# A graph network's kernel: the edge part's row-by-constant terms as a product on TensorE, and an x tile held longer in the dense part

**Profile.** How to read it: one execution, slowest core, us unless ns; L and a number is a source line. 1 busy time by engine, 2 the same in 40 slices (tenths; PEclk the granted TensorE clock), 3 DMA queues, 4 the chain that set the end, 5 groups by cost and what they waited for, 6 DMA issues and landing times. The chain is left out here.

```text
span 5563.8 us, 112548 instructions
## 1 busy us (share of the span) xinstructions
PE 4288.7 (77%) x26353; PEld 3692.4 (66%) x26353; DVE 3655.8 (66%) x10835; ACT 2967.7 (53%) x10502; POOL 3403.5 (61%) x3486
## 2 busy tenths in 40 slices
PE   5777878888888888888886766668777668665877
PEld 5777777777788888788885655545655554554466
DVE  5666666676667777777774656645755774888466
ACT  2555555555656666666663753346665556333632
POOL 3777777666664455445553545557866656776677
PEclk7998898999999999999997875579999989888998
DMA  2444443233323333333332422245555656555633
GB/s 71 124 116 125 121 117 121 106 111 109 110 106 113 114 114 116 116 114 117 116 113 99 106 66 81 80 119 168 147 149 177 167 154 192 153 160 152 183 104 89
DMA packets 577674, 683.25 MB, mean 123 GB/s; under 512 B 66856, under 2 KB 439867, under 8 KB 577430
## 3 DMA queue, kind: packets, MB, share of 16 engines
q1 hardware_dynamic: 516438, 537.87, 28.7%
q0 software_dynamic: 61120, 144.14, 11.2%
HBM read 254.30 MB, written 428.31 MB: 123 GB/s over the span
## 5 line engine op out<-in xcount | busy, mean ns | idle before, releaser
L1245 PE MATMUL AB<-CR,M 128*128 128x256 f32 (+1 forms) x2000 | 689.3, 430 | 479.1 <-ACT CR L1324 473.5
L672 ACT ACTIVATE square<-U 128x256 f32<-128x256 f32 x1600 | 652.6, 410 | 413.7 <-DVE U L738 388.2
L842 POOL TENSOR_TENSOR WO<-U,S 128x512 f32<-128x512 f32 x400 | 416.3, 1044 | 737.8 <-DVE S L769 637.4
L1245 PEld LDWEIGHTS AB<-CR,M 128*128 128x128 f32 x2000 | 357.0, 212 | 710.2 <-ACT CR L1324 690.4
L721 DVE TENSOR_TENSOR LO<-TB,HI 128x512 fp32r<-128x512 f32 x800 | 551.2, 689 | 412.5 <-ACT HI L657 409.0
L657 ACT CAST HI<-TB 128x512 fp32r<-128x512 f32 x800 | 465.6, 582 | 668.6 <-PE TB L132 656.8
L1240 PE MATMUL AB<-GA,SM 128*128 128x256 f32 (+1 forms) x2000 | 648.0, 410 | 192.6 <-DMA GA<-table_w,src_row 88.6
L1169 POOL DMA_INDIRECT GA<-table_w,src_row x600 | 589.3, 982 | 240.1 <-issue 142.0
L125 PE MATMUL MB<-nw_hi,LO 128*128 128x256 f32 x2400 | 693.2, 289 | 0.0
L125 PE MATMUL MB<-nw_lo,HI 128*128 128x256 f32 x2400 | 692.2, 288 | 0.0
L125 PE MATMUL MB<-nw_hi,HI 128*128 128x256 f32 x2400 | 689.6, 287 | 0.0
(11 more groups left out here) (295 smaller groups left out, 13178.0 us busy)
## 6 DMA issues: line engine op xcount, KB each, us to landing
table_w<-WO SPq DMA_DIRECT2D x400, 256.0 KB, 2.0
table_w<-ZT SPq DMA_DIRECT2D x300, 256.0 KB, 2.6
B<-table_w SPq DMA_DIRECT2D x300, 256.0 KB, 4.8
table_w<-WE SPq DMA_DIRECT2D x200, 256.0 KB, 2.0
table_ws<-WS SPq DMA_DIRECT2D x200, 256.0 KB, 2.0
table_x<-xt SPq DMA_DIRECT2D x200, 132.0 KB, 1.7
table_sx<-XS SPq DMA_DIRECT2D x200, 132.0 KB, 1.7
xt<-in_x_dram SPq DMA_DIRECT2D x200, 128.0 KB, 2.2
```

The lines of the kernel that those rows point to most:

```text
L672: sq = nc.scalar.activation(square[l][:, g, :], of, ACT.Square, scale=SHRINK_OF[s], accum_out=norm2[l][:, g:g + 1])
L842: nc.gpsimd.tensor_tensor(to[:, :, :], of[:, :, :], S[l][:, :].unsqueeze(2).to_broadcast([P, G, H]), ALU.mult).then_inc(w_done[l], 1)
L1245: nc.tensor.matmul(AB[p][:, g, 0:w], M0[p][:, g, :], CR[1 - g][:, 0:w], start=False, stop=True).then_inc(summed, 1)
```

**Old kernel.**

| | before |
|---|---|
| time, median of three | 5,555.6 us |
| the profiled execution's own time | 5,565.35 us |
| span of the profiled execution | 5,563.8 us |
| TensorE matmul busy | 4,288.7 us (77%) |
| VectorE busy | 3,655.8 us (66%) |
| GpSimd busy | 3,403.5 us (61%) |
| ScalarE busy | 2,967.7 us (53%) |
| granted TensorE clock, mean | 0.893 |

**Task.**

```python
def conv(x, W, b):                       # src, dst, dinv: 12,500 edges among 50,000 nodes
    h = x @ W
    agg = segment_sum(h[src] * (dinv[src] * dinv[dst])[:, None], dst, num_segments=50000)
    return agg + (dinv * dinv)[:, None] * h + b

def l2norm(x):
    return x / maximum(sqrt(sum(x * x, axis=-1, keepdims=True)), 1e-12)

def f(z):
    return conv(l2norm(conv(z, Wf1, bf1)), Wf2, bf2) + z

dinv = rsqrt(segment_sum(ones, dst) + 1.0)
z = l2norm(conv(x, W1, b1))              # x 50000 x 128, W1 128 x 256, Wf1 and Wf2 256 x 256
k1 = f(z); k2 = f(z + 0.5 * k1); k3 = f(z + 0.5 * k2); k4 = f(z + k3)
z = z + (k1 + 2 * k2 + 2 * k3 + k4) / 6
y = x + conv(z, W2, b2)                  # W2 256 x 128
out = (y - mean(y)) / sqrt(var(y) + 1e-5)
```

**Change tried.** In the dense part the scaled copy of x (XS, table sx) and the sum of x and a constant row (XK) are no longer made by GpSimd: the scale of a row is kept in a spare column of its x row, the constant row goes into the bias product, and the x tile is held until step 5 and loaded anew behind it. The normalised output and its store come one slot later. In the edge part, round 1 gathers from x and takes the row's scale into SM. The terms with constant rows (k and h, e and bf1) are no longer made by GpSimd: round 2 builds a table of nine rows of coefficients per 128 edges (row_dram) and a matrix of constant rows (spread), and rounds 3, 5, 7 and 9 load the coefficients of a unit (RW) and add one more product for each group of 128 edges. The first of the base's terms is a plain scaling by VectorE in round 3 and one by ScalarE in rounds 5 and 7; in round 7 an addition moves from VectorE to GpSimd; M0 is made by GpSimd instead of ScalarE in rounds 1, 3, 5 and 7. In every round the loads stand ahead of the stores in SyncE's queue. The core of the diff, moved to the left:

```diff
...
-W_OF = {"x": XW, "sx": XW, "w1": H, "w2": H, "w3": H, "ws": H}
-tables = {name: nc.dram_tensor(f"table_{name}", (T_ROWS - (E_PAD if w < H else 0), w), fp32).ap() for name, w in W_OF.items()}
+W_OF = {"x": XW, "w1": H, "w2": H, "w3": H, "ws": H}
+tables = {name: nc.dram_tensor(f"table_{name}", (T_ROWS, w), fp32).ap() for name, w in W_OF.items()}
+row_dram = nc.dram_tensor("row_dram", (E_PAD // P, 9, P), fp32).ap()
...
-bias_p = sb("bias_p", [P, G, 2, D], fp32r, dense)
+bias_p = sb("bias_p", [P, 2, G, D], fp32r, dense)
...
+        for n, (of, to) in enumerate(((b1_bc, bias_y), (g1_bc, bias_r), (prod[:, 2, :], bias_d), (kb_bc[:, 0, :], bias_p),
+                                       (h_bc, bias_p))):
+            w = D if n >= 3 else H
             for g in range(G):
-                to_g = to[:, 1, g, :] if n == 3 else to[:, g, :]
+                to_g = to[:, n - 3, g, :] if n >= 3 else to[:, g, :]
...
+    S0 = [xt[:, l, :, D + 1] for l in range(LANES)]
...
             if s == 0:
-                wait_apart(sp, x_in[l], count(n, 16, 16))
-                store(tables["x"], n, l, xt[:, l], t0_out, 2, 0)
-
-        def results(i, k):
-            if slot(i, k) is None:
-                return
-            s, l, n = slot(i, k)
-            if s == 0:
-                wait_apart(sp, xs_done[l], count(n, 2, 1))
-                store(tables["sx"], n, l, XS[l][:, :, :], t0_out, 2, 1)
-                following = (n[0], n[1] + 1) if not isinstance(n[0], int) else (n[0] + 1, 0)
-                if not isinstance(n[0], int) or following[0] < ITERS:
-                    wait_apart(sp, t0_out[l], count(n, 32, 32))
-                    wait_apart(sp, transposed[l], count(n, 5, 1))
-                    sp.wait_ge(xs_done[l], count(n, 2, 2))
-                    sp.dma_start(xt[:, l, :, 0:D], by_row(x, following, l)).then_inc(x_in[l], 16)
+                wait_apart(sp, s_done[l], count(n, 10, 2))
+                store(tables["x"], n, l, xt[:, l], t0_out, 1, 0)
...
+        def following(i, k):
+            if slot(i, k) is None:
+                return
+            s, l, n = slot(i, k)
+            if s == 5:
+                after = (n[0], n[1] + 1) if not isinstance(n[0], int) else (n[0] + 1, 0)
+                if not isinstance(n[0], int) or after[0] < ITERS:
+                    wait_apart(sp, t0_out[l], count(n, 16, 16))
+                    wait_apart(sp, res_done[l], count(n, 2, 1))
+                    sp.dma_start(xt[:, l, :, 0:D], by_row(x, after, l)).then_inc(x_in[l], 16)
...
         def position(i, k):
-            inputs(i, k)
+            following(i, k - 2)
             results(i, k - 3)
-            outputs(i, k - 4)
+            outputs(i, k - 5)
...
-            normalised(i, k - 3)
+            normalised(i, k - 4)
...
-                        in1=XK[l][:, g, :], op0=ALU.mult, op1=ALU.add)
+                        in1=xt[:, l, g, 0:D], op0=ALU.mult, op1=ALU.add)
...
-            if s == 0:
-                pool.wait_ge(s_done[l], count(n, 10, 2))
-                wait_apart(pool, t0_out[l], count(n, 32, 0))
-                nc.gpsimd.tensor_tensor(XS[l][:, :, :], xt[:, l], S0[l][:, :].unsqueeze(2).to_broadcast([P, G, XW]),
-                                        ALU.mult).then_inc(xs_done[l], 1)
-            elif s < 4:
+            if 1 <= s < 4:
...
-            if s == 0:
-                pool.wait_ge(x_in[l], count(n, 16, 16))
-                wait(pool, res_done[l], count(n, 2, 0))
-                nc.gpsimd.tensor_tensor(XK[l][:, :, :], xt[:, l, :, 0:D], kb_bc[:, :, :].to_broadcast([P, G, D]),
-                                        ALU.add).then_inc(xs_done[l], 1)
-            elif s == 2:
...
+    spread = [sb(f"spread{n}", [P, D if n == 3 else H], fp32r, c) for n in range(4)]
+    RW = [sb(f"RW{p}", [P, G, P], fp32r, c) for p in range(2)]
...
-    B1_L, B2_L = [1, 3, 5, 7, 9], [5, 7]
-    GATHERED = ("x", "sx", "w1", "w1", "w2", "w2", "w3", "w3", "ws", "ws")
-    STORED = ("sx", "w1", "w1", "w2", "w2", "w3", "w3", "ws", "ws")
-    BASES = 5
+    B1_L, B2_L, ROW_L = [1, 3, 5, 7, 9], [5, 7], [3, 5, 7, 9]
+    GATHERED = ("x", "x", "w1", "w1", "w2", "w2", "w3", "w3", "ws", "ws")
+    STORED = ("x", "w1", "w1", "w2", "w2", "w3", "w3", "ws", "ws")
+    POOL_ROW_L = [1, 3, 5, 7]
+    DRIFT_OF = (11.0 / 3.0, 14.0 / 3.0, 4.0)
+    ROW_PARTS = [{0: (2 * n, 0), 1: (2 * n, 0), 2: (2 * n + 1, 0), 3: (2 * n + 1, 0), 6: (2 * n, 1), 7: (2 * n + 1, 1)}
+                 for n in range(3)] + [{0: (6, 0), 1: (6, 0), 4: (7, 0), 5: (7, 0), 6: (6, 1), 8: (7, 1)}]
...
+            def row_table():
+                sp.wait_ge(rows_kept, 2)
+                for of, r0, r1 in ((EH[1], 0, 4), (EL[1], 4, 6)):
+                    sp.dma_start(row_dram[:, r0:r1, :], of[0:ET, 0:(r1 - r0) // 2].bitcast(fp32)
+                                 .rearrange("t b g r -> t (b g) r")).then_inc(rows_out, 16)
+                for m, of in enumerate((EH[1][0:ET, 0, 0, :], EH[1][0:ET, 1, 0, :], EL[1][0:ET, 0, 0, :])):
+                    sp.dma_start(row_dram[:, 6 + m, :], of.bitcast(fp32)).then_inc(rows_out, 16)
+                sp.wait_ge(parts_done, 24)
+                sp.wait_ge(zeroed, 6)
+                for n, parts in enumerate(ROW_PARTS):
+                    w_ = D if n == 3 else H
+                    for row, (of, part) in parts.items():
+                        sp.dma_start(spread[n][row:row + 1, 0:w_].bitcast(fp32), PART[of][0:1, part, 0:w_].bitcast(fp32)).then_inc(parts_in, 16)
...
+                if s in ROW_L:
+                    sp.dma_start(RW[p][0:9].bitcast(fp32), row_dram[bass.ds(u * G, G)].rearrange("g c j -> c g j")).then_inc(rw_in[p], 16)
...
-                    first = SLOT_ROW0 + (E_PAD if s in HOP_L else 0)
+                    first = SLOT_ROW0 + (E_PAD if s % 2 == 0 else 0)
...
                 if s == 1:
-                    sp.wait_ge(rt_done, u * 4 + 4)
+                    sp.wait_ge(ri_done, u + 1)
                 elif s == 7:
                     sp.wait_ge(ztil, u + (s * UNITS + 1))
                 elif s in B1_L:
...
                 for p in range(2):
-                    stores(i * 2 + p, p)
                     read(i * 2 + p)
                     loads(i * 2 + (p + 2), p)
+                    stores(i * 2 + p, p)
+            if s == 2:
+                row_table()
...
+            table_ = tables[GATHERED[s]][0:SLOT_ROW0 + (2 if s % 2 else 1) * E_PAD, :]
+            rows_ = src_row2 if s % 2 else src_row
...
-            def residual(u, p):
-                wait_apart(pool, col_kept, u + (UNITS + 1))
-                wait_apart(pool, ri_done, u - 1)
-                nc.gpsimd.tensor_tensor(RT[p], over_units(k_bc[:, :], D), over_row(a1, u, D), ALU.mult).then_inc(rt_done, 1)
-                nc.gpsimd.tensor_tensor(RH[p], over_units(h_bc[:, :], D), over_row(beta, u, D), ALU.mult).then_inc(rt_done, 1)
-                wait_apart(pool, rt_done, u * 4 + 2)
-                wait_apart(pool, b1_in[p], landed(B1_L, s, u, p))
-                nc.gpsimd.tensor_tensor(RT[p], RT[p], RI[p], ALU.add).then_inc(rt_done, 1)
-                wait_apart(pool, rt_done, u * 4 + 3)
-                nc.gpsimd.tensor_tensor(RT[p], RT[p], RH[p], ALU.add).then_inc(rt_done, 1)
-
-            def drift(u, p):
-                wait_apart(pool, coefficients, 4)
-                wait_apart(pool, e_early, u + (PROD_L.index(s) * UNITS - 1))
-                nc.gpsimd.tensor_tensor(B4[p][:, :, :], over_units(e_bc[:, :], H), over_row((a1, a1_2, a1_4)[k], u, H),
-                                        ALU.mult).then_inc(dr_done, 1)
-                wait_apart(pool, dr_done, u * 2 + (2 * k * UNITS + 1))
-                nc.gpsimd.tensor_tensor(B4[p][:, :, :], B4[p][:, :, :], over_units((bf1_bc, f2_bc, f4_bc)[k][:, :], H),
-                                        ALU.subtract).then_inc(dr_done, 1)
+            def continued(u, p):
+                wait(pool, summed, (u + s * UNITS) * 2 - 2)
+                nc.gpsimd.tensor_scalar(M0[p][0:1, :, :].rearrange("a g p -> a (g p)"), seg_bc[0:1, u * (G * P):(u + 1) * (G * P)],
+                                        0.0, None, ALU.is_equal).then_inc(goes_on, 1)

             def directions(u, p):
                 wait_apart(pool, b1_in[p], landed(B1_L, s, u, p))
                 wait_apart(pool, b2_in[p], landed(B2_L, s, u, p))
                 nc.gpsimd.tensor_tensor(B2[p][:, :, :], B1[p][:, :, :], B2[p][:, :, :], ALU.add).then_inc(x_done, 1)
+                wait_apart(pool, x_done, u + 1)
+                wait_apart(pool, b3_in[p], landed([7], s, u, p))
+                nc.gpsimd.tensor_tensor(B2[p][:, :, :], B2[p][:, :, :], B3[p][:, :, :], ALU.add).then_inc(ws_added, 1)

...
-                if s == 1 and there(1):
-                    residual(u + 1, o)
-                if s in BASE_L and there(1):
-                    drift(u + 1, o)
+                if s in POOL_ROW_L and there(4):
+                    continued(u + 4, p)
+                if s == 2 and 10 <= u < 16:
```

(186 more changed lines are left out.)

22 lines of the change are left out of this document (5 added, 17 removed).

**Outcome.** Change in run time: -2.3%.

The changed kernel took 5,428.1 us (median of four runs, 5,418.5 to 5,431.5) against 5,552.2 us before: a ratio of 0.977, with a 95% interval of 0.975 to 0.979, or about 124 us less. The profiled execution took 5,429.06 us, with a span of 5,427.2 us, 136.6 us less than the profiled one of before.

A forecast was written before the change was run, and what follows sets the result against it. The prediction took a dense part (about 3,050 us, mostly limited by TensorE) and an edge part (about 2,500 us) held by unit loops. Terms: 70 + 20 + 105 + 60 - 20 = 235 us, so 5,320 us; predicted 5,330 us, between 5,190 and 5,490.

The forecast's parts named there:

- 70 us on a GpSimd that has less to do: Dense part: two whole-tile operations per tile and a ninth of the stores leave GpSimd; half of 140 us, 70 us, is gained.
- 20 us on the later output: Dense part, where TensorE is the limit: the later output spares ScalarE a wait, worth perhaps 20 us.
- 140 us hang on a crowded GpSimd: Dense part, while GpSimd places slot rows: 16.7 against 14.1 us a tile over some 55 tiles, 140 us.
- a unit of 256 edges takes 8.1 us: Round 1: load and additions lie in the loop; additions go, the load moves ahead of the stores; 6 us expected, 105 us less.
- 0.6 us a unit less, 60 us in all: Rounds 3 and 5: GpSimd and VectorE work goes, a TensorE product comes; 0.6 us a unit, 60 us gained.
- eats what VectorE gains, for nothing in sum: Round 7: ScalarE's scaling waits for a late load, ahead of the second carry copy, cancelling VectorE's gain; nothing.
- the way to a slower kernel: ScalarE's load wait holds carries in rounds 5 and 7 by 3 us over 100 units, no dense gain; near 5,690 us; slower 0.09.
- a product of 0.6 us per unit comes on TensorE: Rounds 3, 5 and 7: the work added on TensorE while GpSimd's 1.04 us per unit goes.
- Round 2's 20 us for the table: Round 2: building the row table costs 20 us, subtracted in the sum.

**Why the prediction was right in its sign and range, and where its sum was wrong.**

The forecast was 5,330 us (its terms add up to 5,320), 222 us less than before; the measured time is 5,428.1 us, about 124 us less. The main cause of the gain is the later output in the dense part, with the shorter loop of round 1: with the output put back one slot the kernel took 5,516.1 us, 88 us more, and round 1 went from 429 to 327 us. Nearly half of the expected gain did not show, because in rounds 5 and 7 two engines now wait for loads that are issued late: the two rounds took 824 us where the forecast had 723. With these loads issued earlier, the stores a unit later, and no work added or taken, the two rounds took 616 us and the kernel 5,211.3 us. That the total fell into the range is in part luck, as the dense part came near its forecast for another reason.

**Dense part: the sum near by luck, the reason wrong.** The forecast put 70 us on a GpSimd that has less to do while it also places slot rows, and 20 us on the later output; between the profiled executions the dense part is 114 us shorter. The step that failed is "140 us hang on a crowded GpSimd", of which it counted half. With two operations of the same sizes put back on GpSimd, whose results nothing reads, the dense part ended 7.5 us later (runs with the same dense part differ by up to 10 us). With the output one slot earlier it ended 94 us later, which leaves 19 us for GpSimd's relief, its results that VectorE waited for and the removed store together. (That store was one of seven for each tile, and about an eleventh of the stored bytes, not a ninth.) The ten iterations with slot rows went from 81.8 to 77.9 us each, 39 us of the 114; those behind them run at 67 to 69 us, and what still slows the first ten was not tested. How one wait of ScalarE costs that much, the timeline of the kernel before shows (start, duration, operation, idle time and what ended it), with the clock of the 10 us around it behind:

```profile
2089.77 0.88 ACT L694 ACTIVATE Y<-R,shift,SL 128x128 f32<-128x128 f32 x2 [0.77 <-DVE shift L805]
2090.55 0.35 ACT L655 CAST XH<-TB 128x256 fp32r<-128x256 f32 x1
2090.93 0.42 DVE L718 TENSOR_TENSOR XL<-TB,XH 128x256 fp32r<-128x256 f32 x1 [0.47 <-ACT XH L655]
2091.41 0.80 PE L608 MATMUL MB<-bias_y,ones_of 128*128 128x512 f32 x1 [1.32 <-DVE XL L718]
```

```profile
2090.00:2100.00 10.00, 8.68 (x59) 8.30 (x59) 6.69 (x25) 6.20 (x22) 4.35 (x4) 0.83 0.40 145
```

ScalarE waits 0.77 us for the shift and then normalises for 0.88 us, with the next x tile's high part behind it in its order; VectorE's low part waits for that, and TensorE for the low part, 1.32 us. In this stretch the granted clock falls from 2.4 to 1.2 GHz. Between 2,000 and 2,700 us before the change TensorE waits for 1.32 us 21 times, and never longer; all seven stretches at the low clock begin within 2.2 us of the end of such a wait, and no fall follows so soon on the other 14. One slot later the shift is there: ScalarE waits 0.0 us, TensorE waits 18.4 instead of 46.3 us for the low part in those 700 us and never longer than 1.0 us, and the clock stays at 2.4 GHz. An iteration there takes 67.2 us instead of 68.7 us. How much of this is the waits themselves and how much the clock was not separated. The Trainium skill, in "TensorE: Matmul & The Clock Gate", section "HAM oscillation — how this bites in real kernels", tells of a loop whose waits for data, longer ones than these, make the matmuls behind them run at the low clock; the trace agrees in kind, with waits of 1.32 us. The x tile that now arrives only behind its last use did no harm: TensorE waits for it 2 us between 300 and 900 us, and not at all between 1,000 and 1,600 us.

**Round 1: right.** Said was that a unit of 256 edges takes 8.1 us because a load and GpSimd's two additions lie in the loop, and that it would take 6 us, 105 us less in 50 units; it takes 6.5 us, 102 us less. With the stores put back ahead of the loads there, the round took 356 us: 29 us are the queue's order. The other 73 us are what remains, and were not tested by themselves; By the timeline GpSimd's two additions are the largest work that left the loop: they took 1.4 us a unit, and VectorE had waited 150 us behind them in all. What ends the loop now is the landing of the residual's store: VectorE waits 86.7 us for it.

**Round 3: right in size; round 5: wrong in its sign.** For both the forecast had 0.6 us a unit less, 60 us in all, since GpSimd's work on the constant rows and, in round 5, an operation of VectorE go and a product of 0.6 us comes. Round 3 took 32 us less; no run took its parts one by one. Round 5 took 14 us more. The step that failed is that it was summed like round 3, though in it, as in round 7, ScalarE's scaling waits for a load, and TensorE for the coefficients of the new product (RW). Of the changed kernel's round 5:

```profile
L126 PE MATMUL MB<-nw_hi,EL 128*128 128x256 f32 x200 | 77.2, 386 | 53.6 <-DMA RW<-row_dram 41.0 <-DVE UB L1587 12.4
...
L1339 ACT ACTIVATE B<-B,c 128x256 f32<-128x256 f32 x100 | 45.5, 502 | 123.7 <-DMA B<-table_w 101.5 <-DVE UB L1587 22.2
```

With both loads ahead these waits are 2.4 and 2.3 us, and round 5 took 256 us, 72 us less than before the change.

**Round 7: half of the mechanism, and the size wrong.** It was said that ScalarE's scaling waits for a load issued late, stands ahead of the second carry copy and eats what VectorE gains, for nothing in sum; the round took 57 us more. (As the way to a slower kernel the forecast had named 3 us a unit for this wait in rounds 5 and 7; they lost 0.7 us a unit.) One turn of the changed kernel's loop, from its timeline:

```profile
4762.71 0.37 SPq L1119 DMA_DIRECT2D B<-table_w  x1
4763.28 0.30 SPq L1121 DMA_DIRECT2D RW<-row_dram  x1
...
4765.92 0.91 ACT L1339 ACTIVATE B<-B,c 128x256 f32<-128x256 f32 x2 [5.38 <-DMA B<-table_w]
4766.10 0.55 PE L126 MATMUL MB<-nw_hi,EL 128*128 128x256 f32 x1 [2.58 <-DMA RW<-row_dram]
...
4766.73 0.34 ACT L1345 COPY CR<-AB 1x256 f32<-1x256 f32 x1
...
4767.31 0.69 DVE L1523 TENSOR_TENSOR WB<-AB,ZT 128x512 f32<-128x512 f32 x1 [3.00 <-ACT CR L1345]
...
4770.23 1.89 DVE L1625 SCALAR_TENSOR_TENSOR ZT<-UB,eSD,B 128x256 f32 x2
...
4772.31 0.38 SPq L1119 DMA_DIRECT2D B<-table_w  x1
```

The load goes out at 4762.71, the scaling starts at 4765.92, the carry copy at 4766.73, VectorE's addition at 4767.31, the result at 4770.23, and only when that is written may the next load go out, at 4772.31: 9.6 us for a unit. What the forecast did not see at all is the second wait beside it: the load of RW stands behind the same wait, and TensorE stops 2.58 us for it. With the scaling moved to VectorE, rounds 5 and 7 took 304 and 414 us (342 and 482 in the changed kernel); with RW's load ahead, 287 and 451 us; with both loads ahead, 256 and 360 us. So either wait taken away alone gave about half of what both gave. The term "a product of 0.6 us per unit comes on TensorE" had the products' own size right (0.59 to 0.68 us a unit in these rounds) and left out the load that feeds them; the products fit into rounds that are 72 and 65 us shorter than before the change.

**Outside the sum.** Round 2's 20 us for the table were 23 us. Between the dense part and the edge part 19 us were lost that had no term: a memset of a column of ZT waits for the whole load of ZT, and GpSimd's first gather for that:

```profile
2930.89 8.21 SPq L1087 DMA_DIRECT2D ZT<-table_x  x2
...
2964.27 0.14 DVE L1437 MEMSET ZT<- 128x100 f32 x1 [30.20 <-DMA ZT<-table_x]
...
2964.68 1.01 POOL L1179 DMA_INDIRECT GA<-table_x,src_row  x1 [33.04 <-DVE ZT L1437]
```

**What to carry to other kernels.**

An engine that is far from fully busy (ScalarE was 62% busy between 2,000 and 3,000 us before the change) can still set the pace, through one wait that stands ahead of someone else's input in its order: look at what stands behind a waiting instruction, not at how busy its engine is, and move the wait a slot later. When work moves from one engine to another, or a constant term becomes a product, the load that feeds it moves too: ask at which wait of the queue that load is issued, and whether its buffer is free earlier. Where two waits lie in one loop, taking one away leaves the other: here the two gave 106 and 86 us alone, and with both gone 208 us.

**What the runs showed of the hardware.**

- Between 2,000 and 2,700 us before the change TensorE never waited longer than 1.32 us, and yet the granted clock fell from 2.4 to 1.2 GHz seven times, each time within 2.2 us of the end of one of the 21 waits of that length. With the output one slot later no wait there was longer than 1.0 us and there was no fall; with it one slot earlier again, and the waits of 1.32 us back, there were five falls in the same 700 us, and the granted clock between 1,000 and 1,600 us was 0.94 instead of 1.00.
- GpSimd's additions slow VectorE. In round 7 the combining operation of VectorE (two inputs) took 785 ns on average in the changed kernel, where 60 of 100 ran beside a GpSimd addition (992 ns, against 476 ns for the other 40). It took 494 ns in the run with only RW's load ahead, in which GpSimd was mostly done before (6 of 100 beside one), and 912 ns with both loads ahead (73 of 100). The Trainium skill, in "SBUF — State Buffer", section "SBUF: two separate sides", says that GpSimd and a VectorE operation with two inputs take a shared pair of ports in turn, each for a whole instruction; the trace agrees, with durations that gather at 0.5 us (68 of 100) and at 1.5 us (27). Before the change the operation took 622 ns; with two of them a unit, 0.33 us of the 0.68 us that the moved addition had taken on VectorE came back. In round 1, where GpSimd's additions went, a two-input operation of VectorE fell from 689 to 480 ns.
- A 0/1 row of 256 elements in one partition (M0) takes GpSimd 884 ns on average where ScalarE took 414 ns.
